# One decoder layer: the feed-forward product formed on VectorE, the rotary factor on q alone, and another order of the stages

### What does this kernel compute?

```python
def apply_rope(x, inv_freq):                 # angle = t * inv_freq, one per token
    x1, x2 = (x[..., ::2], x[..., 1::2])
    return jnp.concatenate([x1 * cos - x2 * sin, x1 * sin + x2 * cos], axis=-1)
...
q, k = apply_rope(q, inv_freq), apply_rope(k, inv_freq)
scores = jnp.einsum('bshd,bstd->bsht', q, k) / jnp.sqrt(jnp.float32(HD))
weights = jax.nn.softmax(scores, axis=-1)    # over the heads t of the same token s
attn = jnp.einsum('bsht,bstd->bshd', weights, v).reshape(b, s, HIDDEN) @ wo.T
...
def step(carry, kv_t):                       # the recurrence: k = x, v = ctx
    ...
    y_t = (e1 * aa + e2 * vt) / (e1 * bb + e2)
...
h = jax.nn.silu(_bitlinear(x, w1)) * _bitlinear(x, w2)
return _bitlinear(h, w3)
...
x = _layernorm(x + attention(x)); x = _layernorm(x + recurrence(x, ctx)); x = _layernorm(x + ffn(x))
```

### What was edited?

Three things are changed.

- The feed-forward product. Before, ACT copied each half of the up bank to SBUF (`copy_up`), and POOL multiplied it by the gate (`hidden`). Now DVE multiplies the gate by the up bank in PSUM, and neither the copy nor its buffers are there. The second half of the up projection waits for the product of the first half, where it waited for the copy.
- The rotation. Before, DVE formed two products of q and k with cos and sin (`rope`), and POOL combined them (`rotate`). q and k of one score belong to the same token and are turned by the same angle, so their scalar product changes by the factor cos^2 + sin^2 alone. Now DVE multiplies q by this factor (`turn_gain`, from a table made once), and ACT copies k.
- The order. All five lists have another order, and some stages work on another tile (d) in a step than before; the number of steps is 22 where it was 21. One-time work (rounding the weights and the like) stands one or two steps later in most lists. `load_xT` is issued one step earlier.

```diff
...
@@ -133,6 +126,8 @@
+        sin_sq = sb("sin_sq", [P, HH])
+        turn_gain = sb("turn_gain", [P, HH])
@@ -149,9 +144,7 @@
-        qk_cos = sb("qk_cos", [P, 2 * HEADS, 2, HH])
-        qk_sin = sb("qk_sin", [P, 2 * HEADS, 2, HH])
-        qk_rot = sb("qk_rot", [P, 2 * HEADS, PAD])
+        qk_pad = sb("qk_pad", [P, 2, HEADS, PAD])
...
@@ -330,6 +321,7 @@
                 if k.t > 0:
+                    wait(sp, qk_projected, k.t - 1)
                     wait(sp, v_projected, k.t - 1)
@@ -363,15 +355,12 @@
-            due = Due()
-
             def step(at):
-                if due("FFN weights", at(1)):
-                    load_ffn_weights()
-                on(at(0), load_xT)
-                on(at(3), load_ctx)
-                on(at(1), load_x)
+                once(at(1), load_ffn_weights)
+                on(at(2), load_x)
+                on(at(-1), load_xT)
                 on(at(5), store)
+                on(at(1), load_ctx)
@@ -386,7 +375,7 @@
             def project_qk(k):
                 wait(pe, ld_xT[k.slot], 16 * (k.pair + 1))
-                wait(pe, rope_products, k.t)
+                wait(pe, k_copied, k.t)
                 for h in range(HALVES):
...
@@ -494,11 +493,13 @@
             def up(k, half):
                 if half == 0:
+                    if k.t == 0:
+                        pe.wait_ge(ffn_ready, 1)
                     wait(pe, xqT_ready, k.t + 1)
                     wait(pe, res_done[2], k.t)
                 else:
                     wait(pe, gate_done, 2 * k.t + 1)
-                    wait(pe, up_copied, 2 * k.t + 1)
+                    wait(pe, hid_done, 2 * k.t + 1)
                 cols = slice(half * FH, (half + 1) * FH)
@@ -524,32 +525,24 @@
-            due = Due()
-
             def step(at):
+                on(at(2), weigh_v, 1)
+                on(at(5), turn_hq)
                 on(at(0), project_qk)
+                on(at(5), down)
+                once(at(2), sum_weights)
+                on(at(4), turn_xq)
+                on(at(2), turn_attn)
+                on(at(1), block_v)
+                on(at(4), up, 0)
+                on(at(1), shift)
+                on(at(2), project_out)
                 on(at(4), up, 1)
-                on(at(2), project_out)
-                on(at(1), shift)
                 on(at(0), project_v)
                 on(at(3), turn_y)
+                on(at(0), score)
                 on(at(1), weigh_v, 0)
                 on(at(2), turn_k)
-                on(at(1), weigh_v, 1)
-                on(at(4), turn_hq)
-                if due("constants", at(0)):
-                    for ready, count in ((ld_masks, 32), (consts, N_CONST), (dve_consts, 3), (ld_wo, 16)):
-                        pe.wait_ge(ready, count)
-                on(at(0), score)
-                on(at(4), down)
-                on(at(3), turn_xq)
-                on(at(0), block_v)
-                if due("weight sums", at(0)):
-                    sum_weights()
-                on(at(1), turn_attn)
-                if due("ternary weights", at(3)):
-                    pe.wait_ge(ffn_ready, 1)
-                on(at(3), up, 0)
@@ -569,6 +562,12 @@
             fn(w_step[:], rate[:], ACT.Exp, scale=-1.0).then_inc(decay_exp, 1)
+            def copy_k(k):
+                wait(act, q_copied, k.t + 1)
+                wait(act, qk_dmajor, k.t)
+                fn(qk_pad[:, 1, :, 0:HD], ps_qk[:, C:2 * C].rearrange("p (h d) -> p h d", d=HD), ACT.Copy
+                   ).then_inc(k_copied, 1)
+
             def copy_v(k):
@@ -620,11 +619,6 @@
                 wait(act, gate_done, 2 * k.t + half - 1)
                 fn(th[half][:], ps_a[:, 0:FH], ACT.Tanh, scale=half_gate[:]).then_inc(tanh_done, 1)
-
-            def copy_up(k, half):
-                wait(act, up_done, 2 * k.t + 1 + half)
-                wait(act, hid_done, 2 * k.t + half - 1)
-                fn(up_s[half][:], ps_b[:, 0:FH], ACT.Copy).then_inc(up_copied, 1)
@@ -664,28 +658,24 @@
-            due = Due()
-
             def step(at):
-                on(at(3), layernorm, 0)
-                on(at(5), scale_h)
-                on(at(3), exp_k)
-                on(at(4), layernorm, 1)
-                if due("rounding", at(1)):
-                    round_weights()
+                once(at(2), round_weights)
                 on(at(5), copy_hq)
                 on(at(4), scale_x)
+                on(at(6), layernorm, 2)
                 on(at(4), copy_xq)
+                on(at(2), copy_attn)
+                on(at(0), copy_k)
                 on(at(1), copy_v_blocks)
                 on(at(4), tanh_gate, 0)
-                on(at(2), copy_attn)
-                on(at(4), copy_up, 0)
+                on(at(1), exp_scores, 0)
                 on(at(4), tanh_gate, 1)
-                on(at(4), copy_up, 1)
-                on(at(1), exp_scores, 0)
-                on(at(5), layernorm, 2)
                 on(at(1), exp_scores, 1)
                 on(at(0), copy_v)
+                on(at(2), layernorm, 0)
+                on(at(4), scale_h)
+                on(at(2), exp_k)
+                on(at(3), layernorm, 1)
@@ -700,17 +690,10 @@
-            g.tensor_copy(qk_rot[:, 0:HEADS, HD:PAD], pads[:, 0:1, :].broadcast_to([P, HEADS, HD])).then_inc(consts, 1)
-            g.tensor_copy(qk_rot[:, HEADS:, HD:PAD], pads[:, 1:2, :].broadcast_to([P, HEADS, HD])).then_inc(consts, 1)
+            g.tensor_copy(qk_pad[:, 0, :, HD:PAD], pads[:, 0:1, :].broadcast_to([P, HEADS, HD])).then_inc(consts, 1)
+            g.tensor_copy(qk_pad[:, 1, :, HD:PAD], pads[:, 1:2, :].broadcast_to([P, HEADS, HD])).then_inc(consts, 1)
             g.tensor_copy(v_pad[:, :, HD:PAD], pads[:, 2:3, :].broadcast_to([P, HEADS, HD])).then_inc(consts, 1)
             pool.wait_ge(consts, N_CONST)
-
-            def rotate(k):
-                wait(pool, rope_products, k.t + 1)
-                wait(pool, qk_dmajor, k.t)
-                g.tensor_tensor(qk_rot[:, :, 0:HH], qk_cos[:, :, 0, :], qk_sin[:, :, 1, :], ALU.subtract)
-                g.tensor_tensor(qk_rot[:, :, HH:HD], qk_sin[:, :, 0, :], qk_cos[:, :, 1, :],
-                                ALU.add).then_inc(rotated, 1)
@@ -768,15 +751,10 @@
                                 ).then_inc(nmr_done[i], 1)
-            def hidden(k, half):
-                wait(pool, up_copied, 2 * k.t + half + 1)
-                wait(pool, gate_done, 2 * k.t + half + 1)
-                wait(pool, h_scaled, k.t)
-                g.tensor_tensor(hid[:, half * FH:(half + 1) * FH], gate[half][:], up_s[half][:], ALU.mult
-                                ).then_inc(hid_done, 1)
-
             def ffn_scales(k):
+                if k.t == 0:
+                    pool.wait_ge(w_scales, 5)
                 wait(pool, c_x_done, k.t + 1)
@@ -790,30 +768,22 @@
-                    pool.wait_ge(w_cut, i + 1)
+                    pool.wait_ge(w_cut[i], 1)
                     last = g.tensor_scalar(dst, raw, -MAGIC, 1.0, ALU.add, ALU.mult)
                 last.then_inc(ffn_ready, 1)
-            due = Due()
-
             def step(at):
+                on(at(5), inv_std, 1)
+                once(at(5), ternary_weights)
+                on(at(4), weigh_past)
+                on(at(4), weigh_now)
+                on(at(5), ffn_scales)
+                on(at(4), add_now)
+                on(at(4), pair_dens)
+                on(at(4), cross_terms)
                 on(at(4), divide)
-                on(at(5), hidden, 0)
-                on(at(5), hidden, 1)
                 on(at(3), inv_std, 0)
-                if due("weight scales", at(3)):
-                    pool.wait_ge(w_scales, 5)
-                on(at(1), rotate)
-                on(at(4), inv_std, 1)
-                on(at(3), weigh_past)
-                on(at(3), weigh_now)
-                on(at(3), add_now)
-                if due("ternary weights", at(2)):
-                    ternary_weights()
-                on(at(4), ffn_scales)
-                on(at(3), pair_dens)
-                on(at(3), cross_terms)
-                on(at(5), inv_std, 2)
+                on(at(6), inv_std, 2)
@@ -841,7 +811,12 @@
-            dve.wait_ge(rope_ready, 2)
+            v.tensor_tensor(sin_sq[:], sin_t[:], sin_t[:], ALU.mult).then_inc(rope_ready, 1)
+            dve.wait_ge(rope_ready, 3)
+            v.tensor_tensor(turn_gain[:], cos_t[:], cos_t[:], ALU.mult).then_inc(rope_ready, 1)
+            dve.wait_ge(rope_ready, 4)
+            v.tensor_tensor(turn_gain[:], turn_gain[:], sin_sq[:], ALU.add).then_inc(rope_ready, 1)
+            dve.wait_ge(rope_ready, 5)
@@ -852,24 +827,24 @@
-            groups = 4 * HEADS
-
-            def rope(k):
+            def copy_q(k):
+
+                if k.t == 0:
+                    dve.wait_ge(consts, N_CONST)
                 wait(dve, qk_projected, k.t + 1)
-                wait(dve, rotated, k.t)
-                src = ps_qk[:].rearrange("p (g i) -> p g i", i=HH)
```

(117 more changed lines are left out.)

### What does the profiler show before the change?

One profiled execution on the slowest core, in us unless ns is written; L12 is line 12 of the kernel. 1 busy time (PEld: TensorE's weight loads), 2 busy tenths in 40 slices (PEclk: granted clock), 3 DMA queues, 4 the chain that ended last, 5 costly groups with the idle time before them and its releaser, 6 DMA issues.

```text
span 291.1 us, 9999 instructions
## 1 busy us (share of the span) xinstructions
PE 223.6 (77%) x3778; PEld 151.4 (52%) x3778; DVE 228.6 (79%) x557; ACT 163.2 (56%) x345; POOL 184.7 (63%) x384
## 2 busy tenths in 40 slices
PE   3462996979989898999888989898988785553622
PEld 1341765656655656667656666666665553321211
DVE  2686466688999999999999999999999977564221
ACT  2206232446767768485858585767576756544341
POOL 2203116577797979696779778697979777774311
PEclk9859586889999999797999999999999979755555
DMA  7900101010020202020202020202011000100000
GB/s 210 334 0 2 38 5 52 24 35 23 2 69 9 74 2 78 2 74 2 74 3 75 3 74 3 74 2 74 25 55 39 21 21 18 37 1 20 0 18 18
DMA packets 11968, 12.34 MB, mean 42 GB/s; under 512 B 1872, under 2 KB 11152, under 8 KB 11920
## 3 DMA queue, kind: packets, MB, share of 16 engines
q1 hardware_dynamic: 11200, 11.67, 12.7%
q10 hardware_dynamic: 720, 0.03, 0.2%
HBM read 9.60 MB, written 2.10 MB: 40 GB/s over the span
## 4 chain that ended last, share of the span: by engine, by line
DVE 25%; PE 24%; issue 20%; POOL 17%; ACT 7%; DMA 3%; SPq 1%; DVEq 0%; POOLq 0%; ACTq 0%
PE ps_s L425 6%; POOL hid L775 5%; PE ps_b L518 5%; DVE quad_max L884 4%; DMA w_raw<-w_in 3%; POOL qk_rot L712 3%; DVE qkD L871 3%; POOL qk_rot L711 3%; DVE gate L978 3%; POOL rstd L766 3%; PE ps_qk L393 3%; DVE qk_cos L862 2%; PE ps_a L505 2%; PE ps_b L505 2%; DVE qk_sin L862 2%
## 5 line engine op out<-in xcount | busy, mean ns | idle before, releaser
L393 PE MATMUL ps_qk<-wqkv,xT 128*128 128x512 f32 x64 | 35.6, 686 | 4.8 <-DMA wqkv<-wqkv_in 4.8
L622 ACT ACTIVATE th<-ps_a,half_gate 128x352 f32<-128x352 f32 x32 | 17.7, 553 | 35.1 <-PE ps_b L505 35.1
L734 POOL TENSOR_TENSOR frac<-state,now 128x512 f32<-128x512 f32 x16 | 20.3, 1268 | 24.2 <-DVE state L948 24.2
L425 PE MATMUL ps_s<-qkD 20*64 20x64 f32 x1024 | 25.2, 242 | 10.8 <-DVE qkD L871 7.5
L775 POOL TENSOR_TENSOR hid<-gate,up_s 128x352 f32<-128x352 f32 x32 | 29.7, 931 | 3.7 <-ACT up_s L627 1.6
L425 PEld LDWEIGHTS ps_s<-qkD 20*64 20x64 f32 x1024 | 20.9, 150 | 16.4 <-DVE qkD L871 7.2
L766 POOL TENSOR_TENSOR rstd<-var_eps,minus_half 128x1 f32<-128x1 f32 x48 | 26.3, 549 | 3.8
L586 ACT ACTIVATE probs<-ps_s 128x512 f32<-128x512 f32 x32 | 18.6, 591 | 16.0 <-PE ps_s L440 16.0
L871 DVE STREAM_TRANSPOSE qkD<-qk_rot 128x512 f32<-128x512 f32 x32 | 20.9, 691 | 6.5 <-POOL qk_rot L712 5.5
L643 ACT ACTIVATE x<-res,nmr,rstd 128x256 f32<-128x256 f32 x32 | 19.3, 603 | 10.5 <-POOL nmr L768 10.5
L978 DVE SCALAR_TENSOR_TENSOR gate<-th,ps_a 128x352 f32<-128x352 f32 x32 | 16.1, 502 | 11.4 <-ACT th L622 11.4
(11 more groups left out here) (115 smaller groups left out, 629.7 us busy)
## 6 DMA issues: line engine op xcount, KB each, us to landing
xT<-xT_in SPq DMA_DIRECT2D x16, 128.0 KB, 2.4
x_res<-x_in SPq DMA_DIRECT2D x16, 128.0 KB, 2.3
ctxT<-ctxT_in SPq DMA_DIRECT2D x16, 128.0 KB, 2.2
out<-y_out SPq DMA_DIRECT2D x16, 128.0 KB, 1.7
w_raw<-w_in SPq DMA_DIRECT2D x2, 704.0 KB, 7.1
wqkv<-wqkv_in SPq DMA_DIRECT2D x2, 384.0 KB, 4.0
w_raw<-w_in SPq DMA_DIRECT2D x1, 640.0 KB, 8.8
wo<-wo_in SPq DMA_DIRECT2D x1, 256.0 KB, 5.1
```

Of the source, the lines that this page charges most:

```text
L393: last = mm(ps_qk[:], xT[k.slot][:, h, :], wqkv[:, h, 0:2 * C], start=h == 0, stop=h == 1)
L425: last = mm(ps_s[64 * half:64 * half + 64, g % 2, col:col + BLK], kk, q, start=(g < 2 and b < 2), stop=False, skip_group_check=True)
L734: g.tensor_tensor(frac[:].rearrange("p i h n -> p (i h) n"), state[:].rearrange("p i h n -> p (i h) n")[:, :, 0:P], now[:].rearrange("p i ...
```

### What were the times without the change?

| what | us |
|---|---|
| time, median of 3 (lowest to highest) | 296.25 (295.87 to 297.29) |
| the profiled execution's own time | 293.11 |
| span of the profiled execution | 291.1 |
| DVE busy in the span | 228.6 (79%) |
| PE busy in the span | 223.6 (77%) |
| POOL busy in the span | 184.7 (63%) |
| ACT busy in the span | 163.2 (56%) |

### What did the forecast say?

The prediction took DVE as the limit in the even stretch, busy 15.61 of 16 us. From 296.25 us it took 4 (even stretch), 2 (fill) and 1 (run-out), giving 289 us, with a range of 280 to 298.

### Faster or slower?

The edit saved 4.3% of the run time.

| what | before | changed |
|---|---|---|
| time, median (us) | 296.06 | 283.94 |
| ratio to before, 95% interval | | 0.9572 (0.9499 to 0.9644) |
| span of the profiled execution | 291.1 | 281.4 |
| DVE busy | 228.6 | 223.3 |
| PE busy | 223.6 | 221.7 |

The changed kernel takes 4.3% less time. The medians differ by 12.1 us and the two profiled spans by 9.7 us; only the 9.7 us can be followed in the traces. The ratio leaves out one execution of the changed kernel, at 286.68 us, in which the granted clock was lower.

The account below looks back on a forecast made before the run.

Parts of the forecast that it names:

- The side: Whole kernel: faster by over 0.5%, at a chance of 0.70; within 0.5% had 0.10, slower by over 0.5% had 0.20.
- the even stretch: Steady tiles, DVE the limit: 13.6 us a tile, 0.27 less than 13.87, giving 4 us over 15 periods.
- the fill: Start of the kernel: one-time work no longer stands in front of the first tiles' stages, saving about 2 us.
- the run-out: End of the kernel: feed-forward chain about as long, the rotation's shorter path saves about 1 us once.
- DVE's balance: DVE's work per tile: 1.35 us of rotary products off, 1.41 us on, so it grows by 0.06 us.
- DVE's idle time: Per tile: DVE no longer waits for POOL's product or rotation, so its 0.35 us of idle time should shrink.
- Shorter short instructions because POOL is less busy: DVE's 0.446 us cast read as waiting for POOL at something shared; about 0.25 us back over such short instructions.
- The other side: Slower by over 0.5%, chance 0.20: second up projection waits for DVE, 0.3 us a tile, with 22nd step, about 300 us.

### Why was the prediction right in its side and wrong in its parts?

I forecast 289 us; measured were 283.94 us against 296.06 us before. The side was right and the time lay in the range of 280 to 298 us. But of the three terms of the sum (4 us in the even stretch, 2 us in the fill, 1 us in the run-out) none had the right size, and one reason was wrong. That the sum came near is partly luck: the fill gave 6.7 us more than forecast, while the two others together gave 1.0 us, where 5 us were forecast. And 2.4 of the 12.1 us between the medians are in no trace.

The landmark below is DVE's maximum over the feed-forward product of a tile (`amax_h`), near the end of the tile's work. "One tile" is the distance of DVE's scans of two neighbouring tiles, where the granted clock is 1.00.

**The main cause.** It is the new order together with the rotary factor on q, and nearly all of it is in the fill: the first maximum starts at 62.0 us instead of 70.7, which is 8.7 of the 9.7 us of span. The kernel with the new order and the factor, but with the product still on POOL, has all of that: 62.3 us, and a span of 280.1 us against 281.4 in the changed kernel.

| kernel | time (us) | first feed-forward maximum (us) | one tile, full clock (us) |
|---|---|---|---|
| before | 296.06 | 70.7 | 13.68 |
| both arithmetic parts, old order | 301.26 | 70.1 | 14.21 |
| product on DVE alone, old order | 318.77 | 71.8 | none at the full clock |
| arithmetic of before, new order | 312.05 | 68.7 | 14.7, in every second tile |
| factor on q, new order | 282.32 to 295.4, median 291.04 | 62.3 | 13.48 |
| changed kernel | 283.94 | 62.0 | 13.30 |

With both arithmetic parts the new order brings 301.26 - 283.94 = 17.3 us. With the arithmetic of before it costs 312.05 - 295.15 = 16.9 us (295.15 us is the kernel before beside it). The factor on q brought 318.77 - 301.26 = 17.5 us in the old order (DVE forming the product), though the slower of those two kernels also ran at lower mean clocks (0.770 to 0.791 against 0.827 to 0.846). In the new one (POOL forming it) it brought 312.05 - 291.04 = 21.0 us by the median, 29.7 us by the fastest execution and 16.7 us by the slowest. It takes 1.35 - 0.42 = 0.93 us a tile off DVE, which over 16 tiles is 15 us of the engine that sets the pace, and POOL's two instructions out of the path between the projection and the scores. The product on DVE puts 1.04 us a tile back.

One kernel is missing: the factor on q alone in the old order, with the product on POOL, was not run. That the gain needs the new order is therefore shown only with the product on DVE (301.26 us, first maximum at 70.1 us). How fast the factor alone would be in the old order is open.

**DVE's balance: right, and too little.** I worked out that DVE's own work grows by 0.06 us a tile: 1.35 us off, 1.41 us on. Measured were 1.35 off and 1.46 on, 0.11 more. The mistake was to look at the two parts as one balance. They differ in their place: a product that stands on POOL can be waited for by DVE's maximum. With the product put back on POOL in the new order DVE was busy 0.81 us less a tile (the product's 1.04 us overlap their neighbours) and waited 0.94 us for it. So moving it is nearly neutral for the pace (13.48 and 13.30 us a tile), and a large loss in the old order without the factor (318.77 us).

**DVE's idle time: forecast to shrink, and it did not.** I expected that DVE would no longer wait for POOL, and that its 0.35 us of idle time a tile would shrink. In a tile at the full clock DVE was idle 0.40 us before and 0.44 us after, and the trace of before has no wait of DVE for POOL in that tile. The pace came from DVE's busy time, 13.28 us before and 12.86 after: 0.30 us of it is the cast below, 0.05 us the first residual, 0.11 us two statistics that now stand next to each other and overlap.

**The even stretch: 4 us forecast, 2.65 us measured, and 1.6 us of it given back.** The forecast was 13.6 us a tile instead of 13.87, over 15 tiles. The 13.87 us were a mean over tiles at different clocks, not the pace at the full clock, which was 13.68 us. By the same mean the pace was forecast well: the first 11 intervals took 152.58 / 11 = 13.87 us before and 149.93 / 11 = 13.63 us after. At the full clock a tile took 13.30 us, 0.38 less, but some tiles of the changed kernel take 14.3 us, as those from 109.84 and from 178.06 us, at a clock of 0.88. What failed is that the last four intervals were counted in: they took 57.35 us where they took 55.74, and the granted clock from 210 to 225 us was 0.66 where it was 1.00. With the product put back on POOL, in the same order of stages, the clock stayed at 1.00 in that window and the four intervals took 56.36 us. So 0.6 us of the loss came there without the lower clock in that window. Why the clock fell in the one execution and not in the other is open.

**Shorter short instructions because POOL is less busy: the wrong reason.** The size was met: DVE's cast of 16 numbers a partition (the row maxima, to bf16) went from 0.446 us to 0.183 us, 0.26 us where I expected 0.25. But with both arithmetic parts in the old order POOL was busy only 135.2 us, and the cast still took 0.48 us in the median. What counts is which instruction of POOL runs beside it. The timelines of POOL and DVE of the kernel before, then of the kernel with both arithmetic parts in the old order, then of the changed one:

```profile
163.91 0.51 POOL L749 TENSOR_TENSOR cross<-frac 128x128 f32<-128x128 f32 x1
...
163.98 0.48 DVE L896 CAST max_hi<-row_max 128x16 bf16<-128x16 f32 x1
```

```profile
164.53 0.51 POOL L740 TENSOR_TENSOR cross<-frac 128x128 f32<-128x128 f32 x1
...
164.59 0.48 DVE L882 CAST max_hi<-row_max 128x16 bf16<-128x16 f32 x1
```

```profile
163.08 0.19 POOL L760 TENSOR_TENSOR half_gate<-c_x,k_gate 128x1 f32<-128x1 f32 x1
163.22 0.47 POOL L762 TENSOR_TENSOR s_up<-c_x,k_up 128x1 f32<-128x1 f32 x1
...
163.11 0.18 DVE L871 CAST max_hi<-row_max 128x16 bf16<-128x16 f32 x1
163.21 0.43 DVE L890 TENSOR_TENSOR attn<-o_tok,o_rec 128x256 f32<-128x256 f32 x1
```

In the first two the cast starts 0.06 to 0.07 us after POOL's product of 0.51 us and ends 0.03 to 0.04 us after it; by these rows it waits for it to end. With the product alone on DVE in the old order, where the cast falls at changing points of POOL's product, it took 0.26 us when 0.24 us of the product were left (at 96.59 us) and 0.37 us when 0.34 us were left (at 128.44 us). In the new order, from the fifth tile on, the cast stands where POOL has only products of one element a partition.
**The fill: 2 us forecast, 8.7 us measured.** I expected that the one-time weight work no longer stands in front of the first tiles. With that work alone moved a step later in the kernel before, the time was 301.52 us: tile 0's heads were normalised 11.3 us sooner, and its residual started at 42.7 us where it had been 42.2. With the work moved a step earlier in the changed kernel the first feed-forward maximum came at 61.6 us, against 62.0 without that move. So it is not the place of this work but the order of the tiles' stages. In the changed kernel tile 0 is normalised at 30.1 us instead of 35.1, and needs 32.0 us from there to its feed-forward maximum instead of 35.6. With both arithmetic parts but the old order the first maximum stayed at 70.1 us. The fill needs the factor too: the new order with the old arithmetic had its first maximum at 68.7 us, and with the factor at 62.3. Which single stage of the new order does it was not tried; all the lists changed at once, that of the loads among them.

**The run-out: 1 us forecast.** From the last feed-forward maximum to the end it was 12.1 us in both kernels, nothing gained, and the last four intervals before it lost 1.6 us, as said above.

**The other side.** The way I named, a wait of 0.3 us a tile because the second up projection waits for DVE's product, is real: with both arithmetic parts in the old order the second gate waited 0.31 us for its tanh in the even tiles. That the time of 301.26 us is near the 300 us that I had given it is partly chance: a tile took 0.53 us more than before at the full clock, so the wait is a little over half of it. In the changed kernel about 2 us of other work of DVE (a reciprocal, a residual and two statistics) stand between that product and the second gate, and from 100 to 204 us no gate waits for its tanh.

### What carries over to other kernels?

Where an engine's list is 97% full, the sum of what a change takes off and puts on says little: the same instructions took 14.21 us a tile in one order and 13.30 us in another. Judge each moved stage by who waits for it, and measure a new division of work and its order together, since here both arithmetic parts without the order made the kernel slower by 2%, and the order without them by 6%. Run each part of the arithmetic alone as well: here one such kernel, the factor alone in the old order, is missing, and with it the proof that the order was needed. Look for algebra that removes work from the full engine and a hop at once, as the factor on q did. A fill is a path through one tile's stages: moving a wait out of the way of one stage is worth nothing if the next one meets it.

### What did the runs show of the hardware?

- A short cast on DVE can wait for POOL's instruction beside it: it took 0.17 us in the first four tiles of the kernel before and 0.47 to 0.48 us in 11 of the 12 later ones, in which POOL's product of 0.51 us had started just ahead of it.
- It goes the other way too. In the changed kernel POOL's product of one element a partition took 0.47 us, while its neighbour of the same form took 0.19 us. It starts at 163.22 us, just after DVE's normalisation of the heads, which reads two SBUF tensors and runs from 163.21 to 163.64 us. The Trainium skill says in the same section of "SBUF — State Buffer" that a VectorE instruction with two SBUF inputs contends with a GpSimd instruction that reads SBUF; this row agrees.
- One and the same kernel (new order, factor on q, product on POOL) took from 282.32 to 295.4 us, and its mean granted clock fell from 0.885 to 0.836 with the time. The executions of before beside it stayed within 294.37 to 297.22 us, at 0.849 to 0.831. Why this kernel's clock varies so much is open, and with it whether DVE's product gains anything: by the medians it is worth 7 us, by the fastest executions (282.32 and 282.21 us) nothing.
